# Perceiver layer with FP4 weights: normalised gate and up values in their final place, small operands in PSUM, other orders

### What is the reference?

```
x = x + xattn(layernorm(x), ctx)      # autocorrelation attention: Wq, Wk, Wv, top-4 lags, softmax, Wo
x = x + attn(layernorm(x))            # q/|q| * sum(k/|k| * v), W_qkv and W_out
x = x + ffn(layernorm(x))

def fp4_quant_dequant(x):             # blocks of 16 along the last dim
    scale = max(max(abs(xb)) / 6, 1e-12)
    xn = xb / scale
    idx = searchsorted([0.25, 0.75, 1.25, 1.75, 2.5, 3.5, 5.0], abs(xn))
    return [0, 0.5, 1, 1.5, 2, 3, 4, 6][idx] * sign(xn) * scale

def ffn(x):                           # w_gate, w_up (1408, 512), w_down (512, 1408), all f32
    h = silu(fp4(x) @ fp4(w_gate).T) * (fp4(x) @ fp4(w_up).T)
    return fp4(h) @ fp4(w_down).T
```

### What does the change do?

Normalised gate and up values no longer go back to their raw place: N writes them to wgu, and every later stage of these pieces (A, L, S, T, O, W) reads and writes them there, 16 runs of 64 values to a partition, with the scale broadcast over the 16 elements. PSUM slots hold them in the same order. A raw place is free for the next load after N instead of after W. The small tiles sums and wsh_raw lie in PSUM, and ind and nind are copied there once. Kinds and all orders are new.

```diff
@@ -131,41 +131,41 @@
     return np.array(cols)
 
 
-KINDS = "PQQQOQQQKPKQOKQDK"
+KINDS = "DUQDPPKPPPQQKUKKK"
 NON_D = [u for u in range(NU) if KINDS[u] != "D"]
 SLOTS = (5, 3, 1)
 
 LOADS = """
-    piece0 piece1 first rows piece2 late piece3 piece4 piece5 piece6 wk piece7 piece8 wq piece9 wv piece10 piece11
-    wo piece12 piece13 wkk wqq wvv piece14 wout piece15 piece16
+    piece0 piece1 first piece2 late piece3 piece4 piece5 rows piece6 wk piece7 piece8 wq piece9 wv piece10 piece11
+    piece12 wo wqq wkk piece13 piece14 wvv wout piece15 piece16
 """
 
 
 PE_ORDER = """
-    prime ctx@1 pair0@0 M0 M1 fill104@1 biask@2 biasq@1 M2 k xdft@2 ks@0 M3 q M4 biasv@2 corr@1 M5 v wT@0 ab@1 M6
-    ot0@0 ot1 y0@2 y1 pair1@1 M7 xT@1 M9 y2 sdT@0 kk@1 qq@0 M11 norm@1 vv@2 qT@0 kvT@2 t0@0 z@1 M12 pair2@2 t1@0
-    fill212@2 t2@2 t3@1 xq0@0 xq1@2 M14 gu0 gu1 t4@0 t5@5 hT0@7 t6@6 t7@0 t8@7 dn0@5 dn1 dn2 hT1@4 t9@6 t10@0 dn3
+    prime pair0@0 ctx@2 M1 xdft@2 biask@0 k M2 biasq@1 ks@2 q M4 M5 corr@2 biasv@0 v wT@2 M7 ab@0 y0@2 ot0@0 ot1 M8
+    y1 fill102@0 pair1@0 M9 xT@1 y2 M10 sdT@0 kk@2 qq@1 M11 norm@0 vv@1 qT@0 kvT@1 t0@2 z@0 M13 pair2@2 t1@1 t2@2
+    fill210@0 t3@1 t4@0 xq0@2 xq1@1 fill303@0 gu0 gu1 t5@0 hT0@5 t6@6 t7@7 dn0@4 t8@5 dn1 t9@6 hT1@0 dn2 dn3 t10@0
     dn4 dn5
 """
 
 ACT_ORDER = """
-    L0@1 A0 B0 A1 L1@0 sd0 ctx eye warmexp A2 L2@1 L3@0 A3 A4 xn k B4 xdft ks A5 L4@1 A6 L5@0 O4 lags exp L6@1 A7 wT
-    v warmsqrt A8 B8 ot A9 L7@0 B9 L9@1 xT sd1 x0 A10 sdT A11 B10 kk sq0 L11@0 qq sq1 root qT A12 L12@1 B12 t0 O12
-    sd2 t1 a0@1 x1 A13 t2 t3 A14 L14@0 xq0 B13 xq1 A15@0 warmsilu g0 A16 B16 a1@2 g1 t4 hT0 t5 t6 t7 a2@2 hT1 t8 t9
-    t10
+    sd0 A0@0 ctx eye A1 L1@1 warmexp xn A2 O1 xdft A3@1 A4 L2@0 L4@1 B4 k A5 B5 A6 ks L5@0 B6 A7 lags B7 exp L7@1 A8
+    wT v B8 L8@0 warmsqrt ot A9 B9 L9@0 A10 L10@1 sd1 xT x0 sdT L11@0 A11 A12 kk sq0 qq sq1 root B12 A13 qT L13@1 t0
+    O13 x1 sd2 t1 a0@0 t2 A14 t3 xq0 t4 xq1 B14 A15 B15 g0 A16 a1@2 warmsilu g1 hT0 t5 t6 a2@2 B16 t7 t8 hT1 t9 t10
 """
 
 DVE_ORDER = """
-    R0 C0 V0 R1 C1 V1 statsa0 statsa1 R2 C2 V2 lna0 lna1 R3 C3 R4 C4 V3 lna2 lna3 V4 W0 W1 lna4 lna5 R5 R6 lna6 C5
-    V5 W2 R7 C6 V6 R8 W3 C7 V7 prod0 prod1 spec0 C8 spec1 R9 topk0 topk1 C9 V8 topk2 topk3 topk4 topk5 V9 W5 o0 o1
-    R10 C10 V10 W6 R11 statsb0 statsb1 lnb6 lnb0 lnb1 C11 lnb2 V11 lnb3 lnb4 lnb5 lnb7 R12 C12 W7 W9 R13 V12 norm1
-    norm C13 norm2 norm3 V13 norm4 W11 norm5 kv aT R14 R15 z C14 statsc0 C15 statsc1 R16 lnc6 lnc0 lnc1 r0 V14 c0 v0
-    n0 lnc3 lnc2 C16 lnc4 lnc5 lnc7 s0 d0 m0 V15 V16 W14 S15 T15 u0 r1 c1 v1 n1 s1 d1 m1 u1 r2 c2 v2 n2 s2 d2 m2 out
+    R0 C0 V0 R1 statsa0 statsa1 lna0 C1 V1 lna1 R2 S0 C2 lna2 lna3 lna4 V2 R3 C3 lna5 R4 lna6 C4 V3 V4 T0 R5 R6 S3
+    C5 T3 C6 V5 R7 V6 C7 V7 R8 W2 C8 V8 R9 prod0 prod1 ind spec0 C9 spec1 W4 topk0 V9 topk1 topk2 R10 topk3 topk4
+    C10 topk5 V10 W5 o0 o1 R11 W7 R12 W8 statsb0 statsb1 lnb6 C11 lnb0 V11 C12 lnb1 lnb2 V12 lnb3 lnb4 lnb5 lnb7 W9
+    R13 W10 C13 V13 R14 norm1 W11 norm norm2 C14 norm3 norm4 norm5 kv aT V14 R15 R16 z statsc0 C15 statsc1 lnc6 lnc0
+    lnc1 r0 c0 C16 v0 n0 lnc3 lnc2 lnc4 lnc5 lnc7 s0 d0 m0 V15 V16 u0 r1 c1 v1 n1 s1 d1 m1 u1 r2 c2 v2 n2 s2 d2 m2
+    out
 """
 
 POOL_ORDER = """
-    N0 N1 B1 N2 N3 B2 N4 B3 N5 N6 B5 B6 N7 N8 N9 B7 N10 S8 T8 N11 W4 B11 S10 W8 N12 T10 W10 N13 W12 N14 N15 B14 S13
-    N16 T13 S16 W13 W15 T16 W16
+    N0 N1 B1 N2 N3 N4 B2 W0 N5 N6 N7 N8 W1 S6 T6 N9 N10 W3 B10 N11 N12 W6 B11 N13 S12 B13 T12 W12 W13 N14 N15 N16
+    S14 S15 T14 W14 T15 W15 S16 T16 W16
 """
 
 
@@ -252,13 +252,11 @@
         sdind = sb("sdind", [P, NH])
         sdrow = sb("sdrow", [NH, P])
         guard = sb("guard", [P, 1])
-        sums = sb("sums", [P, 2, HH])
         pbd = sb("pbd", [P, 2, NH, HH])
         lags = sb("lags", [HEADS, TOPK + SEQ])
         lagged = sb("lagged", [HEADS, TOPK + SEQ])
         top = sb("top", [HEADS, 8])
         negm = sb("negm", [HEADS, 1])
-        wsh_raw = sb("wsh_raw", [HEADS, SEQ])
         exs = sb("exs", [HEADS, 1])
         exr = sb("exr", [HEADS, 1])
         wsh = sb("wsh", [HEADS, SEQ])
@@ -276,6 +274,9 @@
         early_home, late_home = banks[:, 7, :], banks[:, 3, :]
         negw, newton, newton2 = (early_home[:, at:at + 2] for at in (416, 418, 420))
         scl_n = early_home[:, 432:448]
+        wsh_raw = early_home[0:HEADS, 144:208]
+        sums = early_home[:, 208:224].rearrange("p (a h) -> p a h", h=HH)
+        ind, nind = early_home[:, 240:242], early_home[:, 242:244]
 
         order = list(stages(DVE_ORDER))
         late_pieces = [i for st, i in order[order.index(("u", 0)):] if st == "R"]
@@ -335,10 +336,20 @@
         def blocks(ap):
             return ap.rearrange("p (b e) -> p b e", e=QB)
 
-        def scaled(u):
+        def gate_up(u):
+            return wgu[:, :, u * PCOLS:(u + 1) * PCOLS]
+
+        def values(u):
+            return gate_up(u) if u < NGU else blocks(piece(u))
+
+        def like(u, ap):
+            return ap.rearrange("p (a b) -> p a b", b=PCOLS if u < NGU else QB)
+
+        def each(u, per_block):
             if u < NGU:
-                return wgu[:, :, u * PCOLS:(u + 1) * PCOLS].rearrange("p e c -> p c e")
-            return blocks(piece(u))
+                return per_block[:, u, :].unsqueeze(1).broadcast_to([P, QB, PCOLS])
+            nb = piece_width(u) // QB
+            return per_block[:, u, 0:nb].unsqueeze(2).broadcast_to([P, nb, QB])
 
         def halves(u):
             return piece_width(u) // 512
@@ -395,8 +406,7 @@
             for what, i in stages(LOADS):
                 if what == "piece":
                     if i >= NRAW:
-                        name, value = written(i - NRAW)
-                        sp.wait_ge(s[name], value)
+                        sp.wait_ge(s["pool_norm"], i - NRAW + 1)
                     at = (i - NGU) * JOB
                     src = w_gate_up[i] if i < NGU else w_down[:, at:at + piece_width(i)]
                     sp.dma_start(piece(i), src).then_inc(ld_raw[i % NRAW], 16)
@@ -408,10 +418,6 @@
 
         @block.gpsimd
         def _(pool):
-            def per_block(values, u):
-                nb = piece_width(u) // QB
-                return values[:, 0:nb].unsqueeze(2).broadcast_to([P, nb, QB])
-
             pool.memset(idle[:, :], 0.0).then_inc(s["pool_idle"], 1)
             pool.memset(consts[:, :], EPS / C_ROOT ** 2).then_inc(s["pool_idle"], 1)
             pool.memset(zero[:, :], 0.0).then_inc(s["pool_idle"], 1)
@@ -419,18 +425,20 @@
             for st, i in stages(POOL_ORDER):
                 if st == "N":
                     pool.wait_ge(s["dve_rcp"], i + 1)
-                    pool.tensor_tensor(blocks(piece(i)), blocks(piece(i)), per_block(rcp[:, i, :], i),
+                    nb = piece_width(i) // QB
+                    dst = gate_up(i).rearrange("p e c -> p c e") if i < NGU else values(i)
+                    pool.tensor_tensor(dst, blocks(piece(i)), rcp[:, i, 0:nb].unsqueeze(2).broadcast_to([P, nb, QB]),
                                        ALU.mult).then_inc(s["pool_norm"], 1)
                 elif st == "B":
                     pool.wait_ge(s["act_bend_p"], numbered("PKQOU", i))
                     pool.tensor_scalar(shape(i), shape(i), 1.0, GRID, ALU.mult, ALU.add).then_inc(s["pool_grid"], 1)
                 elif st == "S":
                     pool.wait_ge(s["act_grid"], numbered("PKO", i))
-                    pool.tensor_tensor(piece(i), piece(i), shape(i),
+                    pool.tensor_tensor(values(i), values(i), like(i, shape(i)),
                                        ALU.add).then_inc(s["pool_shift"], 1)
                 elif st == "T":
                     pool.wait_ge(s["pool_shift"], numbered("K", i))
-                    pool.tensor_tensor(piece(i), shape(i), piece(i),
+                    pool.tensor_tensor(values(i), like(i, shape(i)), values(i),
                                        ALU.subtract).then_inc(s["pool_round"], 1)
                 elif st == "W":
                     if KINDS[i] == "K":
@@ -439,7 +447,7 @@
                         pool.wait_ge(s["act_out"], numbered("OU", i))
                     else:
                         pool.wait_ge(s["dve_round"], numbered("D", i))
-                    pool.tensor_tensor(scaled(i), blocks(piece(i)), per_block(scl[:, i, :], i),
+                    pool.tensor_tensor(values(i), values(i), each(i, scl),
                                        ALU.mult).then_inc(s["pool_w"], 1)
 
         @block.scalar
@@ -529,13 +537,13 @@
                             act.wait_ge(s["pe_round"], numbered("PQOU", v))
                         else:
                             act.wait_ge(s["pool_round"], numbered("K", v))
-                    act.activation(shape(i), piece(i), ACT.Square, scale=BEND).then_inc(s["act_bend_p"], 1)
+                    act.activation(like(i, shape(i)), values(i), ACT.Square, scale=BEND).then_inc(s["act_bend_p"], 1)
                 elif st == "B":
```

(32 more changed lines are left out.)

### What did one profiled run look like?

One profiled execution on the slowest core, in us unless ns is written; L12 is line 12 of the kernel. 1 busy time (PEld: TensorE's weight loads), 2 busy tenths in 40 slices (PEclk: granted clock), 3 DMA queues, 4 the chain that ended last, 5 costly groups with the idle time before them and its releaser, 6 DMA issues.

```text
span 108.7 us, 2501 instructions; the slowest of 8 cores (104.5 to 108.7 us)
## 1 busy us (share of the span) xinstructions
PE 80.0 (74%) x1016; PEld 49.8 (46%) x1016; DVE 73.9 (68%) x140; ACT 60.4 (56%) x95; POOL 68.6 (63%) x48
## 2 busy tenths in 40 slices
PE   4205049894690989867699997979849998689990
PEld 1005015643330437523435355539744997568660
DVE  0177779999999999978996087599703548643401
ACT  5006994389855559984745308437990815138150
POOL 3036493959499278699999998019499804992000
PEclk9999999999999759999955899599995999999999
DMA  2999999999999999999966000000000000000001
GB/s 60 247 217 317 305 341 321 309 348 329 310 354 342 320 327 350 335 326 350 310 206 253 2 0 0 6 0 0 0 6 0 6 6 6 6 0 0 0 6 48
DMA packets 4046, 18.13 MB, mean 167 GB/s; under 512 B 450, under 2 KB 578, under 8 KB 3010
## 3 DMA queue, kind: packets, MB, share of 16 engines
q1 hardware_dynamic: 4036, 17.98, 51.6%
HBM read 17.85 MB, written 0.13 MB: 165 GB/s over the span
## 4 chain that ended last, share of the span: by engine, by line
DVE 37%; PE 34%; DMA 11%; issue 9%; POOL 3%; SPq 3%; ACT 1%; DVEq 0%
DMA raw<-in_w_gate_up 11%; PE banks L1020 10%; DVE wgu L623 10%; PE banks L851 9%; DVE banks L584 8%; PE banks L1055 5%; DVE rcp L614 3%; PE banks L1043 3%; PE banks L884 3%; PE banks L841 2%; POOL raw L422 2%; SPq L402 2%; DVE sdind L715 2%; DVE wsh L761 1%; DVE scl L587 1%
## 5 line engine op out<-in xcount | busy, mean ns | idle before, releaser
L422 POOL TENSOR_TENSOR raw<-raw,rcp 128x1024 f32<-128x1024 f32 (+1 forms) x17 | 32.0, 1882 | 15.8 <-DVE rcp L614 15.6
L584 DVE TENSOR_REDUCE banks<-raw 128x64 f32<-128x1024 f32 (+1 forms) x17 | 19.9, 1183 | 7.5 <-DMA raw<-in_w_gate_up 7.5
L547 ACT ACTIVATE banks<-raw 128x1024 f32<-128x1024 f32 x12 | 12.2, 1018 | 10.6 <-POOL raw L422 6.9
L532 ACT ACTIVATE vb<-raw 128x1024 bf16<-128x1024 f32 (+1 forms) x16 | 16.2, 1019 | 1.6 <-POOL raw L422 1.6
L623 DVE TENSOR_TENSOR wgu<-banks,scl 128x1024 f32<-128x1024 f32 x8 | 14.9, 1903 | 0.0
L884 PE MATMUL banks<-vb,plus 128*128 128x512 bf16 x24 | 8.7, 449 | 5.8 <-ACT minus L522 4.0
L1020 PE MATMUL banks<-wgu,wqq 32*64 32x192 f32 (+1 forms) x512 | 11.3, 324 | 1.5 <-issue 1.5
L1020 PEld LDWEIGHTS banks<-wgu,wqq 32*64 32x64 f32 x512 | 10.1, 138 | 3.2 <-issue 2.9
L429 POOL TENSOR_TENSOR raw<-raw,vb 128x1024 f32<-128x1024 f32 (+1 forms) x4 | 7.5, 1886 | 4.8 <-ACT vb L535 4.6
L442 POOL TENSOR_TENSOR raw<-raw,scl 128x1024 f32<-128x1024 f32 (+1 forms) x4 | 6.8, 1716 | 5.6 <-ACT raw L538 5.5
L426 POOL TENSOR_SCALAR vb<-vb 128x1024 bf16<-128x1024 bf16 x8 | 8.4, 1045 | 3.0 <-ACT vb L532 2.5
(11 more groups left out here) (150 smaller groups left out, 140.4 us busy)
## 6 DMA issues: line engine op xcount, KB each, us to landing
raw<-in_w_gate_up SPq DMA_DIRECT2D x11, 512.0 KB, 13.0
raw<-in_w_down SPq DMA_DIRECT2D x5, 512.0 KB, 16.9
w_first<-in_Wk SPq DMA_DIRECT2D x1, 1024.0 KB, 16.1
w_first<-in_Wq SPq DMA_DIRECT2D x1, 1024.0 KB, 20.4
w_first<-in_Wv SPq DMA_DIRECT2D x1, 1024.0 KB, 23.9
wo<-in_Wo SPq DMA_DIRECT2D x1, 1024.0 KB, 19.0
wkk<-in_Wkk SPq DMA_DIRECT2D x1, 1024.0 KB, 18.5
wqq<-in_Wqq SPq DMA_DIRECT2D x1, 1024.0 KB, 21.4
```

The lines of the kernel that those rows point to most:

```text
L422: pool.tensor_tensor(blocks(piece(i)), blocks(piece(i)), per_block(rcp[:, i, :], i), ALU.mult).then_inc(s["pool_norm"], 1)
L532: act.activation(shape(i), piece(i), ACT.Square, scale=BEND).then_inc(s["act_bend_p"], 1)
L547: act.activation(laid(i), piece(i), ACT.Copy, scale=-1.0).then_inc(s["act_lay"], 1)
L584: return mark(dve.tensor_reduce(dst, blocks(data), AX_X, ALU.max, apply_absolute_value=True))
```

### How long did it take before?

| | |
|---|---|
| time, median of 3 | 111.63 us (110.82 to 113.33) |
| profiled execution, its own time | 110.82 us |
| its span | 108.7 us (slowest core; 104.5 to 108.7) |
| busy in the span: TensorE | 80.0 us, 74% |
| VectorE | 73.9 us, 68% |
| GpSimd | 68.6 us, 63% |
| ScalarE | 60.4 us, 56% |
| HBM read | 17.85 MB, nearly all by 55 us |
| chain that ended last | VectorE 37%, TensorE 34%, DMA 11%, issue 9% |

### What happened to the run time?

New time over old: 0.912, so faster.

The kernel after the change takes 102.78 us (median of 12 runs, 101.44 to 108.72) where the kernel before takes 112.64 us (13 runs, 110.82 to 114.37): a ratio of 0.912, with an interval of 0.906 to 0.917. That is 9.9 us less. The three longest of the 12, 107.7 to 108.7 us, had cores of one die at a lower clock. The forecast was 106.2 us, with a range down to 103.5.

The account below looks back on a forecast made before the run. VectorE bounds the kernel to about 47 us, then the attention chain, then gate/up and down on TensorE. Savings 3.3 + 3.0 = 6.3 us, discounted to 5.4: 111.6 - 5.4 = 106.2 us, between 103.5 and 109.5.

Parts of the forecast that it names:

- where the small operands stood: Ahead of the second norm, at sdind and rkind: tiny operations of 1.44 and 1.64 us shrink towards 0.2, shortening that stretch.
- 3.3 us on VectorE: Attention chain: 1.5 us off ahead of the second norm, 1.4 at sdind and 0.4 at rkind.
- 3.0 ahead of gate/up: TensorE before the first gate/up matmul: no wait behind M14 and its late GpSimd grid step, 3.0 us less.
- 0.9 taken off: Discount from 6.3 to 5.4 us, since M10 and copies L10 ahead of the norm's steps may wait for GpSimd.
- the step that left TensorE's clock as it was: The sum 3.3 + 3.0 us, which has no term for TensorE's clock or for the products behind the stalls.
- the strided scalings: VectorE's eight scalings into wgu: 1.92 to about 1.2 us each, but 12.2 against 11.4 us of work before the second norm.
- the M stage ahead of gate/up: M14 on TensorE delayed gate/up to 83.35 us though the first xqT copy ended at 80.4; removing it gives 3.0 us.
- The feared side: N10, L10, M13 late from fuller GpSimd, or its tail: each gives back 3 us or more, ending at 112; within 2% 0.12.
- The tail it was feared for: End of GpSimd's work: two more K pieces hold the down transposes, giving back 3 us or more.

### Why the forecast had the right sign and too small a size

**The main cause.** Four tiny VectorE operations of the attention layers (pbd, the block-diagonal sums; wsh, the normalised weights; sdind and rkind, head indicators times a scale) read their small operand from SBUF and had to wait for the GpSimd operation that was running: on every core 1.3 us for the 128x32 elements of pbd, 1.4 for the 16x64 of wsh, 1.6 for the 128x2 of sdind; rkind waited on four of the eight cores, up to 1.9 us. With these operands in PSUM they take 0.2 to 0.3 us on every core, although a GpSimd operation is mostly running then too. This part alone, put into the kernel before, took it from 112.91 to 105.73 us; taken out of the kernel after, it brought it from 102.78 to 108.36. It is 7.2 of the 9.9 us one way. The other way it is 5.6 at most: up to 1.7 us of that can be a lower clock, 0.81, at the end of the kernel, and between two executions that both had it the difference is 3.5 us (107.82 - 104.36).

The wait is for GpSimd: on the slowest core of the kernel before the four operations ended at 35.32, 39.44, 52.47 and 65.70 us, and the GpSimd operations that ran when they began ended at 35.28, 39.40, 52.45 and 65.67.

**Right: where the small operands stood.** The forecast was 5.4 us less: 3.3 us on VectorE and 3.0 ahead of gate/up, with 0.9 taken off. It saw that they were on the chain and what they would fall to, and took 3.3 us for them and for the rest of VectorE's work ahead of the second norm. Measured with the small operands alone, the three stretches with the stalls lost 1.7, 1.3 and 0.7 us, 3.7 together. With the whole change the mean core reached the second norm 3.0 us sooner where the forecast said 1.5, lost 0.9 us around sdind (forecast 1.4) and 0.7 around rkind (0.4).

**Wrong: the step that left TensorE's clock as it was.** The sum treated the products behind the stalls as fixed. They were not. Before, TensorE stood idle 3.1 us until pbd was there, 1.1 of them by the stall of pbd, and 1.6 us until sdind was, and kk, qq and z (the key and query products of the second attention and its output product), all of the same size, took 1.95 us on some cores and 2.7 to 3.7 on others, where the granted clock had fallen towards the lower of its two levels (0.63 as the mean of 52 to 60 us on the slowest core). TensorE of the kernel before, its slowest core:

```profile
52.62 0.38 PE L917 MATMUL banks<-late_sb,sdind 128*2 128x128 f32 x2 [1.58 <-DVE sdind L715]
52.92 2.66 PE L851 MATMUL banks<-wkk,xT 128*64 128x256 f32 x16
55.51 1.22 PE L841 MATMUL banks<-rows_sb,sdrow 2*128 2x256 f32 x2
56.66 3.68 PE L851 MATMUL banks<-wqq,xT 128*64 128x256 f32 x16
...
67.34 3.41 PE L851 MATMUL banks<-wout,aT 128*64 128x256 f32 x16 [0.18 <-DVE aT L800]
```

The same products in the kernel after:

```profile
50.25 1.95 PE L863 MATMUL banks<-wkk,xT 128*64 128x256 f32 x16
52.13 0.69 PE L853 MATMUL banks<-rows_sb,sdrow 2*128 2x256 f32 x2
52.76 1.95 PE L863 MATMUL banks<-wqq,xT 128*64 128x256 f32 x16
...
61.80 1.95 PE L863 MATMUL banks<-wout,aT 128*64 128x256 f32 x16 [0.18 <-DVE aT L812]
```

Of these 24 products (three on each of eight cores) 10 were slowed before and 2 after; with the small operands alone in PSUM none was, with the new layout alone, small operands in SBUF, 10. The stretches of these products lost 1.9 us on the mean core with the small operands alone, and 1.3 with the whole change. That the slow products cost what they last longer shows within one execution of the kernel before: from kk to vv took 6.4 us on the three cores where kk and qq ran at 1.95, and 8.1 to 9.7 us on the five others. The value product V of the first attention, behind the wait for pbd, belongs here too: 2.27 to 3.68 us on all eight cores before (mean 3.03), 1.95 on all after, a part of why the second norm came 3.0 and not 1.5 us sooner; how large a part was not measured. The opposite happened to the first key product K: 1.95 us on five cores before, 3.68 on all eight after, and why stays open. The Trainium skill, page "TensorE: Matmul & The Clock Gate", section "Part 1: The HAM clock gate", says that the reduced clock is the default and that activity releases it; the rows agree, 1.95 against 3.68 us for one product, and V, kk, qq and z ran at 1.95 on all cores when matmuls on zeros filled the waits ahead of them. The slow products stood in the trace before, and the sum left them out.

**Missed with it: the slowest core.** The time is that of the slowest of eight cores, and which products ran slow differed from core to core. In an execution of before of 112.91 us the cores spanned 103.5 to 110.8, mean 107.4; in one of 105.69 with the small operands in PSUM, 100.0 to 103.6, mean 101.6. The mean lost 5.8 us and the slowest core 7.2. A sum of durations on one core misses the second effect, here 1.4 us. With the whole change the cores came closer still: in an execution of 102.20 us they spanned 98.3 to 100.4, mean 99.2.

**Missed: what the layout is worth by itself.** The forecast found that the strided scalings would fall from 1.92 to about 1.2 us, which they did (1.21), but that the new kinds and orders would put as much other work there (12.2 against 11.4 us). With the old orders the layout alone was worth 2.1 us (110.79 against 112.91, with ranges that overlap); the mean core of its profiled execution was 3.4 us faster, 1.7 of them before the first attention's correlation.

**Too large: the M stage ahead of gate/up.** The four rounding matmuls of piece 14 (M14) stood ahead of gate/up and were taken away, and gate/up was to start 3.0 us sooner for it. Measured from the scaled tokens (xq) to the first gate/up matmul, the mean core went from 6.3 to 4.5 us, 1.9 less. The sum let gate/up start with the end of the first copy of the transposed tokens. After the change that copy ends at 72.7 us on the slowest core and gate/up starts at 74.2: three filling matmuls stand in the place of the M stage, waited for the second copy and took 0.9 us.

**The feared side.** The forecast took 0.9 us off its sum of 6.3 for rounding matmuls and copies that might wait for a fuller GpSimd. GpSimd got 6.6 us more work where 4 were forecast, and it did cost something: the rounding matmuls of piece 11 (M11) waited 1.0 us for it on the slowest core, and kk to vv takes 7.0 us in the new orders against 6.5 in the old ones. The tail it was feared for did not suffer. The mean of the rest behind gate/up grew from 10.1 to 10.8 us, but by the clock: on the four cores at full clock it took 10.0 us, on the four at 0.81 it took 11.6. With the old orders, the layout, the small operands in PSUM and piece 14 on GpSimd the kernel takes 102.15 us, so the new orders bring nothing that these runs can show.

**What stays open.** The clock's share of the time of the slowest core was not isolated: matmuls on zeros kept it up but overran the waits and moved rkind under a GpSimd operation (114.93 and 114.82 us). What shows that it matters is the kernel with the layout alone, whose eight cores ran the same program: 99.6 to 101.6 us where kk, qq and z all ran at full clock, 103.2 to 107.7 where not, with rkind held up to 1.2 us longer there. What sets the 0.81 at the end of the kernel on some cores is open too.

### What carries over to other kernels?

When an operation of VectorE on a handful of elements takes over a microsecond, add its start and length and look for a GpSimd operation that ends at the same moment; if there is one, move the operand to PSUM, at once and by itself, before any reordering. Count a stall on the chain twice on a kernel like this one: once for its length and once for what TensorE, idle meanwhile, then does at the lower clock, and on eight cores take the slowest core, not the mean. Filling the waits of TensorE with matmuls must be sized by their duration in the trace at the clock that they will find.

### What was not expected of the hardware?

- One operation had two lengths by the phase of another engine. rkind (128x2) took 0.28 us on four cores of the kernel before, 0.65 on one and 1.86 to 1.88 on three, with the same instructions; with the smaller dose of matmuls on zeros in TensorE's waits it took 1.85 to 1.88 us on five cores.
- GpSimd's scaling of a gate or up piece in the new layout (runs of 64 elements, the scale broadcast over the runs) takes 2.37 us, where the old strided one took 1.98 and one within a raw piece takes 1.93. The layout that made VectorE's scaling 0.7 us shorter made GpSimd's 0.4 us longer.
- With the old orders, the layout, the small operands in PSUM and piece 14 on GpSimd, two cores ran at a granted clock of 0.81 from 86 to 97 us, which is neither of the two levels (1.2 and 2.4 GHz, 0.5 and 1.0), while the two others of their die had 1.00. In the profiled execution of the kernel after, four cores had 0.81 from 86 to 99 us. The stretch behind gate/up took 11.8 us on those cores and 10.1 on the others in the first of these kernels, 11.6 and 10.0 in the second.
- The product with Wk took 3.68 us on all eight cores of the kernel after at a granted clock shown as 1.00. Equal products took 1.95 us later in the same execution.
